# Two products of an expert's second layer merged into one of 512 columns

**Profile.** One profiled execution on the slowest core, in us unless ns is written; L12 is line 12 of the kernel. 1 busy time (PEld: TensorE's weight loads), 2 busy tenths in 40 slices (PEclk: granted clock), 3 DMA queues, 4 the chain that ended last, 5 costly groups with the idle time before them and its releaser, 6 DMA issues.

```text
span 650.6 us, 10028 instructions
## 1 busy us (share of the span) xinstructions
PE 586.6 (90%) x3314; PEld 465.0 (71%) x3314; DVE 495.4 (76%) x856; ACT 386.0 (59%) x608; POOL 214.4 (33%) x159
## 2 busy tenths in 40 slices
PE   1647799999999999999999996899999999999991
PEld 0522565775766766766757764578999999999991
DVE  5788358498496795894984987976988888898860
ACT  3297637466566474484665643536677777776750
POOL 1435210321221213203212212032466656657543
PEclk9977899999999999999999998999999999999997
DMA  7552310010010100100200100428677878878712
GB/s 270 184 163 70 135 53 1 1 64 2 14 51 0 50 14 0 64 0 0 64 0 2 63 1 7 187 37 297 211 196 233 255 200 238 249 201 275 206 25 32
DMA packets 36133, 66.97 MB, mean 103 GB/s; under 512 B 7440, under 2 KB 30224, under 8 KB 31504
## 3 DMA queue, kind: packets, MB, share of 16 engines
q1 hardware_dynamic: 29568, 56.74, 25.4%
q0 software_dynamic: 6144, 8.65, 7.6%
q10 hardware_dynamic: 400, 1.31, 0.6%
HBM read 52.54 MB, written 13.11 MB: 101 GB/s over the span
## 4 chain that ended last, share of the span: by engine, by line
PE 67%; DVE 14%; ACT 7%; issue 6%; DMA 2%; POOL 2%; SPq 1%; ACTq 0%; DVEq 0%; POOLq 0%
PE pair L857 15%; PE pair L270 12%; PE pair L272 12%; PE pair L271 12%; DVE arena L1232 4%; PE pair L821 1%; DVE arena L1250 1%; DMA arena<-in_w_proj 1%; PE pair L935 1%; PE pair L929 1%; PE pair L839 1%; PE pair L930 1%; PE pair L951 1%; ACT arena L558 1%; PE pair L980 1%
## 5 line engine op out<-in xcount | busy, mean ns | idle before, releaser
L270 PE MATMUL pair<-rounded 128*128 128x256 f32 (+1 forms) x640 | 206.6, 323 | 0.2 <-DVE rounded L1463 0.2
L272 PE MATMUL pair<-rounded 128*128 128x256 f32 (+1 forms) x640 | 195.2, 305 | 0.0
L271 PE MATMUL pair<-rounded 128*128 128x256 f32 (+1 forms) x640 | 194.8, 304 | 0.0
L449 POOL TENSOR_TENSOR rounded<-arena,rounded 128x512 fp32r<-128x512 f32 (+1 forms) x44 | 72.6, 1666 | 267.4 <-DVE rounded L1282 142.9
L270 PEld LDWEIGHTS pair<-rounded 128*128 128x128 f32 x640 | 122.4, 191 | 8.5 <-issue 4.9
L271 PEld LDWEIGHTS pair<-rounded 128*128 128x128 f32 x640 | 122.4, 191 | 8.1 <-issue 4.5
L272 PEld LDWEIGHTS pair<-rounded 128*128 128x128 f32 x640 | 122.1, 191 | 5.6
L857 PE MATMUL pair<-h,rounded 128*128 128x512 f32 x256 | 118.9, 592 | 0.0
L751 ACT ACTIVATE arena<-pair,arena 128x256 f32<-128x256 f32 x128 | 53.8, 471 | 51.4 <-PE pair L272 51.3
L857 PEld LDWEIGHTS pair<-h,rounded 128*128 128x128 f32 x256 | 47.8, 189 | 38.4 <-issue 34.6
L632 ACT ACTIVATE h<-pair 128x512 f32<-128x512 f32 x64 | 38.0, 594 | 56.6 <-PE pair L272 55.6
(11 more groups left out here) (194 smaller groups left out, 992.0 us busy)
## 6 DMA issues: line engine op xcount, KB each, us to landing
zT<-in_fc SPq DMA_DIRECT2D x32, 1024.0 KB, 7.3
zT<-in_x SPq DMA_DIRECT2D x16, 256.0 KB, 4.4
token_rows<-arena SPq DMA_DIRECT2D x8, 512.0 KB, 3.0
arena<-in_x SPq DMA_DIRECT2D x8, 512.0 KB, 3.6
y<-arena SPq DMA_DIRECT2D x8, 512.0 KB, 2.9
arena<-in_fc_b SPq DMA_DIRECT2D x16, 128.0 KB, 4.2
arena<-in_w_proj SPq DMA_DIRECT2D x1, 1280.0 KB, 8.1
arena<-in_w_fk SPq DMA_DIRECT2D x1, 1024.0 KB, 6.4
```

The source lines that it names most:

```text
L270: nc.tensor.matmul(o, wh, xh, start=start, stop=False)
L271: nc.tensor.matmul(o, wh, xl, start=False, stop=False)
L272: return nc.tensor.matmul(o, wl, xh, start=False, stop=stop)
L449: G.tensor_tensor(lo, v, hi.bitcast(F32), ALU.subtract).then_inc(done, 1)
```

**Timings so far.**

- profiled execution, its own time: 652.37 us
- span of the profile: 650.6 us
- busy PE, DVE, ACT, POOL: 586.6, 495.4, 386.0, 214.4 us
- one expert's slot, 604.55 to 616.50 us: 11.95 us: PE 11.95, DVE 10.19, ACT 8.46, POOL 6.75 us busy
- granted TensorE clock in that slot: 1.00
- DMA share and traffic in that slot: 0.70, 228 GB/s

**Reference program.**

```python
xe = xn[idx]                                                  # 16 experts x 256 tokens x 256 channels
h = jnp.einsum('ecd,efd->ecf', xe, fc1_weight) + fc1_bias[:, None, :]
h = jax.nn.gelu(h, approximate=False)                         # 16 x 256 x 1024
y = jnp.einsum('ecf,edf->ecd', h, fc2_weight) + fc2_bias[:, None, :]
contrib = (y * gates[:, :, None]).reshape(-1, d)
output = jnp.zeros((n_tokens, d), dtype=x.dtype).at[flat_idx].add(contrib)
```

**Patch.** The high and the low part of w2 lie side by side for each of the eight blocks of hidden units. One matmul multiplies the high hidden part by both, 512 columns, into both halves of a PSUM bank; low x high goes into the first half as before. VectorE then makes the result in two steps: first half plus bias, and the second half added to that.

```diff
-            for w in (w2_h, w2_l):
-                w.append(round_take(FF * C).rearrange("p (f d) -> p f d", f=FF))
+            w2_both.append(round_take(FF * 2 * C).rearrange("p (f k d) -> p f k d", f=FF, k=2))
+            w2_h.append(w2_both[-1][:, :, 0, :])
+            w2_l.append(w2_both[-1][:, :, 1, :])
...
             def fc2_product(k, fp, i, h):
                 t = slice(h * P, (h + 1) * P)
-                return product3((R_, O_)[k][:, h, 0:C], he_h[fp][:, i, t], he_l[fp][:, i, t],
-                                w2_h[k][:, 2 * fp + i, :], w2_l[k][:, 2 * fp + i, :],
-                                start=(fp == 0 and i == 0), stop=(fp == 3 and i == 1))
+                o, f = (R_, O_)[k], 2 * fp + i
+                stop = fp == 3 and i == 1
+
+                def low():
+                    return M.matmul(o[:, h, 0:C], he_l[fp][:, i, t], w2_h[k][:, f, :], start=False, stop=False)
+
+                if stop:
+                    low()
+                last = M.matmul(o[:, h, :], he_h[fp][:, i, t], w2_both[k][:, f, :, :].rearrange("p k d -> p (k d)"),
+                                start=(fp == 0 and i == 0), stop=stop)
+                return last if stop else low()
...
-                V.tensor_tensor(ye[k], (R_, O_)[k][:, :, 0:C], b2[k].unsqueeze(1).to_broadcast([P, HALVES, C]),
-                                ALU.add).then_inc(ye_ready, 1)
+                tell(dve, V.tensor_tensor(ye[k], (R_, O_)[k][:, :, 0:C], b2[k].unsqueeze(1).to_broadcast([P, HALVES, C]),
+                                        ALU.add), ye_first, e + 1)
+                V.tensor_tensor(ye[k], (R_, O_)[k][:, :, C:2 * C], ye[k], ALU.add).then_inc(ye_ready, 1)
```

More of the change, by code:

```diff
@@ L117, in build @@
         taken[0] = 0
-        w1_h, w1_l, w2_h, w2_l, xe_h, xe_l = ([] for _ in range(6))
+        w1_h, w1_l, w2_h, w2_l, xe_h, xe_l, w2_both = ([] for _ in range(7))
         for _ in range(2):
@@ L265, in build @@
             "fc1_done", "gelu_done", "heh_ready", "hel_ready", "fc2_done", "ye_ready", "yg_ready"))
-        added = sem("added")
+        added, ye_first = sem("added"), sem("ye_first")
         def product3(o, wh, wl, xh, xl, start, stop):
@@ L1494, in last_result @@
                 dve.wait_ge(b2_in[1], 8 * (E - 2) + 16)
-                V.tensor_tensor(ye[1][:, h, :], O_[:, h, 0:C], b2[1], ALU.add).then_inc(ye_ready, 1)
+                tell(dve, V.tensor_tensor(ye[1][:, h, :], O_[:, h, 0:C], b2[1], ALU.add), ye_first, E + h)
+                V.tensor_tensor(ye[1][:, h, :], O_[:, h, C:2 * C], ye[1][:, h, :], ALU.add).then_inc(ye_ready, 1)
             def slot(e, k):
```

**Outcome.** The kernel needs nearly the same time, 0.18% less.

The kernel takes 651.71 us after the change, against 652.73 us before (medians of 18 runs each); the ratio is 0.9982, with a 95% interval of 0.9975 to 0.999. It is a small gain, about 1.0 us, where 2 us of loss were forecast.

A forecast was written before the change was run, and what follows sets the result against it. TensorE bounds the expert stage, then the w1 load cycle takes over: -0.8 us from five faster slots, +3.1 us from nine slower, -0.3 us from the last two, +2.0 us in all, so 654.5 us; range 649.8 to 659.0 us.

The forecast's parts named there:

- ring: Expert stage, one w1 load's issue to the next: 12.09 us before, about 12.35 us after at the median landing.
- TensorE sets the pace, and one wide matmul is cheaper than two narrow ones: Expert stage: TensorE busy through each 11.95 us slot; one 0.23 us product replaces two of 0.12 us.
- The size of that term, 2.6 us: TensorE, second products: 16 x 0.01 = 0.16 us less per slot, about 2.6 us over sixteen experts.
- The ring gets 0.7 us longer behind the landing: From ScalarE's begin on w1 to the next issue: 5.06 us before, about 5.75 us with the added VectorE pass.
- The ring takes over because the landing keeps 6.6 us: Expert stage: w1 landings stay 5.3 to 7.2 us, so nine slots take 12.3 us, 0.35 us more each.
- What closes the ring: On VectorE, making the second low part of w1 frees the buffer for the next load; no separate size given.
- The strongest way to the other side: Expert stage: landings shorten or TensorE's lead covers the lag, the 2.6 us gain stays: 650.1 us; chance of faster 0.36.
- The sum: Expert stage: five slots gain, nine lose, two return to TensorE's pace: -0.8 + 3.1 - 0.3 = +2.0 us, so 654.5 us.

The follow-up runs named there:

- second profile of the change: The change as it is, measured and profiled once more against the kernel before: 651.29 us, ratio 0.9982 (0.9973 to 0.999).

**Why the prediction was wrong.**

The prediction was a loss of 2.0 us. It saw a ring from one load of w1, the first layer's weights, to the next: the load lands, ScalarE rounds it, VectorE splits it and adds the bias, and the next load goes out. The added VectorE pass was to make this ring 12.35 us long, longer than TensorE's slot.

The main cause of the outcome: the merged product shortens the slot of TensorE, which sets the pace, from 11.95 to 11.84 us, and the VectorE pass that it needs costs nothing by itself, because the load of w1 that it delays lands sooner by about as much. Both parts are shown: with the pass alone, matmuls untouched, the kernel took 652.68 us, ratio 1.0005 (0.9997 to 1.0014); the change took 651.71 us, ratio 0.9982 (0.9975 to 0.999).

- **TensorE sets the pace, and one wide matmul is cheaper than two narrow ones: right.** A group of one matmul of 512 columns and one of 256 takes 0.3525 us, against 0.36 us for three of 256. The Trainium skill, "TensorE: Matmul & The Clock Gate", section "Wait — 56ns, not 53.3ns?", states for back-to-back matmuls at 2.4 GHz a fixed cost of about 2.5 ns each beside the columns. Merging saves one matmul, so by that page the estimate is 2.5 ns per group; the trace, at a granted clock of 1.00, has 7 to 7.5 ns, and the measurement decides.

- **The size of that term, 2.6 us: too large.** The step was 16 x 0.01 us per expert, times sixteen experts, where 0.01 us is twice a row of 0.12 us less 0.23 us, the mean of six wide products elsewhere in the kernel. The group saves 0.0075 us, the slot 0.11 to 0.12 us, and thirteen slots count in full: with the second addition moved, the stretch from the transposes of the second slot to those of the last fell from 155.34 to 153.94 us, 1.40 us. Behind it, the stretch from the last transposes to the end of the span is 650.6 - 616.50 = 34.10 us before and 648.8 - 614.75 = 34.05 us in the second profile of the change, so the last part gains almost nothing.

- **The ring gets 0.7 us longer behind the landing: right.** From ScalarE's begin on w1 to the next issue were 5.06 us before and 5.79 us after (5.75 forecast).

- **The ring takes over because the landing keeps 6.6 us: wrong, and this step turned the sign.** The landing, from the issue of the load until its data are in, was treated as a property of the transfer. It depends on when the load is issued. With the pass alone the median landing fell to 5.5 us; with the load held back by some 1.5 us, and no work added on any engine, it fell to 4.8 us and the kernel took 652.63 us (ratio 1.0005, 0.9995 to 1.0014); with the change kept, but the load of the bias and so the load of w1 released after the first addition, it rose to 6.4 us and the kernel took 651.72 us, no better than the change. A fixed landing asked for about 4 us of loss in the first of these and over 12 us in the second.

- **Why the landing shortens: open.** GpSimd issues gathers of rows ahead of the load, and in the traces a load and a gather close together are both slow: with the second gather 1.57 us ahead the load took 6.6 us and the gather 5.7 us, with 2.49 us the load 5.6 us and the gather 2.8 us. The Trainium skill, "DMA: Bandwidth & Descriptors", section "Queues, rings and completion order", states that each DMA engine takes turns, packet by packet, between the queues that have work. The trace agrees as far as those two pairs go; the turns themselves no run shows. The distance alone doesn't explain it: in the first profile of the change, loads 2.1 and 2.2 us behind the gather took 6.9 and 7.2 us, and one 5.24 us behind took 5.3 us, while the held load, 3.55 us behind, took 4.7 us. The hold had also put 2.72 us in place of 0.96 us between the load of the bias and the load of w1. Neither the gathers nor the load of the bias was moved by itself, so which of them a later load escapes is not shown.

- **What closes the ring: wrong in detail.** The prediction let the second low part of w1 free the buffer for the next load. The buffer is free a slot earlier; what holds the load is the load of the bias ahead of it on SyncE, which waits for the result of the second product. Before the change the load went out at 595.13 us, with that low part unfinished until 595.20 us; after it, the load of w1 at 561.08 us stands in the chain behind the second addition at 559.46 us and the load of the bias at 560.34 us. With the load of w1 made to wait for work of the slot ahead as well, its issue stayed where it was and the kernel took 652.49 us.

- **The strongest way to the other side: half right.** It had landings shorten once traffic is spread over longer slots, or TensorE's lead cover the lag. Landings shortened in slots of 11.84 and 11.95 us, because the load came later. The lead did cover part: in the second profile ScalarE waited 1.25 us for one load, and the slot behind it was 0.19 us over 11.84 us.

- **The sum: a slip.** The 652.68 us before and +2.0 us give 654.7 us, not 654.5 us.

Of the 1.4 us, late slots took 0.56 us in the first profile of the change and 0.25 us in the second. The pass has a part in them: with the load of the bias released after the first addition, a load of 7.5 us still made a slot of 12.02 us, as VectorE ran without a gap from the first low part of w1, through both additions, to the rows that TensorE needs. What makes single loads land late, 6.9 us for the one that ended in a slot of 12.45 us, is open.

**What to carry to other kernels.**

Before adding a transfer's landing to a ring as a constant, look at its spread: 5.3 to 7.2 us for loads of one size says that something else moves it, and then a later issue can be free. Follow who releases a transfer through the issuing engine's own order, not only through the buffer that it fills. And size a gain per matmul over a stretch of many of the same kind: 0.01 us in place of 0.0075 us, times 256, is 0.6 us, about half of the error in TensorE's term.

**What the runs showed that was not expected.**

Holding a load of 1 MB back by some 1.5 us shortened its landing from 6.6 to 4.8 us in the median, so it landed no later. One slot of each kernel shows it: 549.62 + 4.7 - 545.33 = 9.0 us behind the transposes, against 547.60 + 6.6 - 544.80 = 9.4 us before. A VectorE pass of 0.69 us, added for fifteen of the sixteen experts, cost nothing that 11 runs could show.
